# First pass of a graph layer: b_in as rows, weights' peaks ahead, degrees behind tile 0, keys' maximum spread in the drain

## The chip, the cores and the metric

The kernel runs on one core of a Trainium2 chip. The metric is the device time of one execution in microseconds (us). Five engines work from lists of their own, in order: PE (matrix multiplies), DVE (vector), ACT (scalar), POOL (GpSimd) and SP, which here only issues transfers. They wait for each other through semaphores (`wait_ge`), and transfers (DMAs) run beside them.

## What is computed

For 10,000 nodes of 512 features and 2,500 edges: a normalisation, a graph convolution, a sliced attention over all nodes, and a small mixture of experts. What the change touches is this part:

```python
xn = layernorm(x)                                    # 10000 x 512
deg = segment_sum(ones, dst) + 1                     # a histogram of the edges' targets
dinv = rsqrt(deg)                                    # scales every row of h
h = xn @ W_gnn                                       # a row of the result gets h * dinv * dinv, and messages
x_mid = xn @ W_in + b_in                             # 8 heads of 64
q = softmax(x_mid @ Wq, over the slices)
k = softmax(x_mid @ Wk, over the 10000 nodes)        # needs the maximum of each column of the keys
```

## The kernel before

The nodes are 79 tiles of 128 rows (the last has 16). `first_pass` makes, tile by tile, the normalised rows as two half-precision parts, transposes them by DMA, and multiplies them with the weights: twelve products for `h` (L733) and twelve for queries and keys (L747), 512 columns each. The weights `W_in` and `Wq`, `Wk` are folded ahead of it into one matrix and are, like `W_gnn`, split into a high and a low half. `second_pass` turns the keys into softmax weights and sums over nodes, `fold` prepares the last weights, `third_pass` makes the output. Between passes all engines meet.

The order on each engine is written out by hand: a prologue of single instructions, and then `over_tiles`, which in step s calls each stage with tile s plus its offset (a stage with offset -2 works on tile s-2). Ahead of the first tile's products stands this chain of set-up:

- The peaks: DVE takes the largest magnitude of `b_in`, `Wq`/`Wk`, `W_in` and `W_gnn` (L525, L528, L531, L538); PE gathers the four and spreads them; DVE makes a power of two of each bound, the weights' scales (`wscale`, L564). High halves on ACT (L700) and low halves on DVE (L570) wait for these.
- The edges: loaded as rows, turned by PE (L795), decoded on DVE to target row and tile number (L513 to L521; `codes_ok`); one-hot rows on POOL (L415) and DVE (`hot_hi`, L534); PE counts with 20 products (L817); one added (L576), a square root on ACT (L715), a reciprocal with one Newton step on DVE (L594 to L602: `dinv`), and `hcoef` (L604), with which ACT scales the rows of `h` (L666).
- The bias row: PE spreads `b_in` (`bcolB`) over `Wq`/`Wk` (L823), DVE splits it, PE adds it as one product (L768), DVE keeps it (L608, L609).
- Tiles 0 and 1: row sums on ACT, `rstd` on POOL (L348, L352, L357), two normalisations on ACT (L639, L644), the low half on DVE (`low_half`, L433).

SP's list holds, in step s: the transposing load of tile s+1 (L316), the store of the halves of tile s+2 (L322), the stores of `h` and of the node's row of tile s (L303, L306), and the load of tile s+5. So the transpose of tile 2 stands behind the store of tile 0's row, which waits for `y_ok`, set by `self_loop` on DVE (L494).

At the end of the pass POOL still fetches `dinv` for the edges' targets, 128 at a time: `gather_dinv` (L378, L381) and `keep_dinv` (L390), both with offset -4. The second pass begins with the keys' maximum: PE transposes the running column maximum (L1089), DVE reduces it (L961) and widens it (L964), PE multiplies (L1094), and DVE copies the result, now in all partitions (L966). Then it subtracts it tile by tile (L973), and compares edges' targets (L992) with a row of targets that SP loads (L173).

Of the kernel before, what the change touches and what calls it, by code (L numbers as in the profile page):

```python
# [28 lines left out]
ALU = mybir.AluOpType  # L29
# [8 lines left out]
P = 128  # L38
# [143 lines left out]
def first_pass(nc, keep, f, x, src, dst, W_gnn, W_in, b_in, Wq, Wk, x16_table, h_table, y_table, dinv_table):  # L182


    with ExitStack() as st:
# [15 lines left out]
        index = m.sb("a_index", [P, 1], I32)  # L201
        dinv_rows = m.sb("a_dinv_rows", [P, 1])
# [29 lines left out]
        bcol = a.sb("p_bcol", [P, PAIRS])  # L232
# [27 lines left out]
        (win_in, wg_in, bd_in, bcol_in, edges_in, dinv_out, spare_out) = (  # L260
            m.sem("p_" + n) for n in ("win_in", "wg_in", "bd_in", "bcol_in", "edges_in", "dinv_out", "spare_out"))
# [29 lines left out]
        with nc.Block() as block:  # L291
# [50 lines left out]
            def _(pool):  # L342
# [81 lines left out]
                hot_rows(14, ETILES)  # L424
                over_tiles(pool, U, [(3, rstd, 2), (-2, normalise_q), (-4, gather_dinv), (-4, keep_dinv)])

            @block.vector
            def _(dve):
# [63 lines left out]
                def self_loop(t):  # L492
# [14 lines left out]
                own.do(nc.vector.tensor_copy(keep.spare[:], spare_i[:]))  # L507
                dve.wait_ge(edges_in, 64)
                nc.vector.tensor_copy(edgesf[:], edges[:]).then_inc(edgesf_ok, 1)
                own.settle()  # L510

                dve.wait_ge(edges_ps, 2)
                own.do(nc.vector.tensor_copy(keep.src[:], ps_q[:, 1, 0:ETILES]))  # L513
                own.do(nc.vector.tensor_copy(keep.dst[:], ps_q[:, 1, ETILES:2 * ETILES]))
                own.do(nc.vector.tensor_copy(keep.dstf[:], ps_q[:, 1, ETILES:2 * ETILES]))
# [6 lines left out]
                dve.wait_ge(bcol_in, 16)  # L522
                nc.vector.tensor_copy(bcolB[:], bcol[:].unsqueeze(2).to_broadcast([P, PAIRS, 64])
                                      ).then_inc(bcolB_ok, 1)
                nc.vector.tensor_reduce(peak[:, 2:3], bcol[:], AX.X, ALU.max, apply_absolute_value=True  # L525
                                        ).then_inc(peaks_ok, 1)
                dve.wait_ge(bd_in, 64)
                nc.vector.tensor_reduce(peak[:, 3:4], bd[:].rearrange("p q h s -> p (q h s)"), AX.X, ALU.max,  # L528
                                        apply_absolute_value=True).then_inc(peaks_ok, 1)
                dve.wait_ge(win_in, 16)  # L530
                nc.vector.tensor_reduce(peak[:, 0:1], win[:], AX.XY, ALU.max, apply_absolute_value=True  # L531
                                        ).then_inc(peaks_ok, 1)
                dve.wait_ge(codes_ok, 1)
                nc.vector.tensor_tensor(hot_hi[:], iota[:, 0:TILES].unsqueeze(1).to_broadcast([P, ETILES, TILES]),  # L534
                                        partf[:, 1, :].unsqueeze(2).to_broadcast([P, ETILES, TILES]),
                                        ALU.is_equal).then_inc(hot_hi_ok, 1)
                dve.wait_ge(wg_in, 16)
                nc.vector.tensor_reduce(peak[:, 1:2], wg[:], AX.XY, ALU.max, apply_absolute_value=True  # L538
                                        ).then_inc(peaks_ok, 1)

                dve.wait_ge(peaks_ps, 1)
                own.do(nc.vector.tensor_reduce(peaks[:], ps_q[0:4, 1, 0:P], AX.X, ALU.max))
# [4 lines left out]
                low_half(Tile(0))  # L547
# [1387 lines left out]
```

## Time and profile before

| | us |
|---|---|
| median of 3 runs | 1085.7 (1083.98 to 1087.49) |
| the profiled execution | 1086.32 |
| its span, first to last instruction | 1084.4 |
| PE busy | 997.0 (92%) |
| DVE busy | 810.3 (75%) |
| ACT busy | 722.9 (67%) |
| POOL busy | 576.9 (53%) |

The profile page shows for each engine how long it was busy in the span. An average of 92% does not say what a change in one stage is worth: for that the stretch of the trace is read in which the change lies, and which wait ends last there. Times below are counted from the first instruction. A row of the timeline gives the start, the duration, the engine, the line, the operation, the tensor written and those read, and in brackets how long the engine had stood idle and what released it. All set-up tensors share one buffer, so they bear one name there, `k_logits`; the line tells them apart.

### The profile page before, as it was taken

What the parts mean: (1) busy time and instruction counts of PE and PEld (TensorE: products, weight loads), DVE (VectorE), ACT (ScalarE), POOL (GpSimd) and SP (SyncE); (2) the same over time, 40 slices, a digit from 0 to 9 for tenths busy, and PEclk for the clock granted to TensorE, in tenths of its full rate; (3) what the DMA queues carried; (4) which work ended last, traced back from release to release, by engine and by line L of the source; (5) the groups of instructions that cost most, each with busy time, mean ns of one, the idle gap of its engine ahead of it and who ended that gap; (6) DMA issues with size and microseconds to landing.
All of it is one profiled execution on the core that took longest, in us unless ns stands there. A gap on an engine that the chain in (4) does not pass through costs nothing. (4 is left out here: it accounts for less than half of the span.)

```text
span 1084.4 us, 22250 instructions
## 1 busy us (share of the span) xinstructions
PE 997.0 (92%) x5586; PEld 549.4 (51%) x5586; DVE 810.3 (75%) x2125; ACT 722.9 (67%) x1601; POOL 576.9 (53%) x1063
## 2 busy tenths in 40 slices
PE   3899999999999999959999767999999998999973
PEld 3444444444444444424444343666666665666651
DVE  4777777777777777745565473589999987999987
ACT  3877777777777777535555324777777776777752
POOL 6244443443343334234444302678878886888793
PEclk8899999999999999969999978999999999999998
DMA  4588889888888888639988842223333323233112
GB/s 157 153 240 242 245 246 240 243 246 242 244 243 243 243 242 243 173 124 243 232 226 233 185 140 80 60 84 112 103 113 99 118 99 98 97 116 98 70 60 88
DMA packets 181018, 183.33 MB, mean 169 GB/s; under 512 B 101567, under 2 KB 104340, under 8 KB 180940
## 3 DMA queue, kind: packets, MB, share of 16 engines
q1 hardware_dynamic: 174848, 171.86, 53.0%
q0 software_dynamic: 5120, 10.50, 4.6%
q8 instruction: 29, 0.48, 0.2%
q14 instruction: 49, 0.40, 0.1%
q10 hardware_dynamic: 972, 0.10, 0.1%
HBM read 74.13 MB, written 87.47 MB: 149 GB/s over the span
## 5 line engine op out<-in xcount | busy, mean ns | idle before, releaser
L733 PE MATMUL ap_h<-w_hi,a_xT 128*128 128x512 f16 x632 | 189.8, 382 | 2.4 <-DMA a_xT<-a_x 2.4
L747 PE MATMUL ap_qk<-w_hi,a_xT 128*128 128x512 f16 x632 | 188.4, 380 | 0.0
L363 POOL TENSOR_TENSOR a_q<-a_q,a_total 128x256 f32<-128x256 f32 x79 | 54.5, 690 | 139.2 <-DVE a_total L484 139.2
L1575 PE MATMUL cp_z<-k_logits 128*128 128x264 f16 x948 | 120.7, 278 | 0.0
L733 PE MATMUL ap_h<-w_lo,a_xT 128*128 128x512 f16 x316 | 120.6, 382 | 0.0
L747 PE MATMUL ap_qk<-w_lo,a_xT 128*128 128x512 f16 x316 | 119.8, 379 | 0.0
L1606 PE MATMUL cp_o<-k_logits 128*128 128x512 f16 x474 | 115.9, 381 | 0.0
L1554 PE MATMUL cp_a<-k_logits,qT_hi 128*128 128x512 f16 x316 | 108.5, 387 | 7.7 <-PEq L1227 7.7
L1848 POOL TENSOR_TENSOR k_logits<-k_logits 128x512 f32<-128x512 f32 x79 | 108.8, 1378 | 1.6 <-ACT c_x L1695 1.5
L1107 PE MATMUL bp_g<-b_x,b_k_hi 128*128 128x512 f16 (+1 forms) x316 | 94.8, 381 | 7.9 <-DVE b_k_lo L982 7.8
L733 PEld LDWEIGHTS ap_h<-w_hi,a_xT 128*128 128x128 f16 x632 | 61.8, 98 | 78.2 <-DMA a_xT<-a_x 3.2
L1575 PEld LDWEIGHTS cp_z<-k_logits 128*128 128x128 f16 x948 | 93.3, 98 | 14.2
L747 PEld LDWEIGHTS ap_qk<-w_hi,a_xT 128*128 128x128 f16 x632 | 62.0, 98 | 58.0 <-issue 0.8
L1673 DVE SCALAR_TENSOR_TENSOR c_x<-c_x,c_mean,k_logits 128x512 f32<-128x512 f32 x79 | 80.7, 1021 | 4.4 <-issue 2.6
L650 ACT ACTIVATE a_q<-a_q,unscale 128x256 f32<-128x256 f32 x79 | 40.1, 507 | 61.3 <-DVE a_q L471 61.3
L1060 ACT ACTIVATE b_k<-b_k,b_ln_act 128x256 f32<-128x256 f32 (+1 forms) x79 | 39.6, 502 | 47.2 <-DVE b_k L973 47.2
L1621 DVE SCALAR_TENSOR_TENSOR k_logits<-cp_a,m_unscale,c_y 128x512 f32<-128x512 f32 x79 | 59.2, 749 | 15.4 <-PE cp_a L1554 7.3
L1606 PEld LDWEIGHTS cp_o<-k_logits 128*128 128x128 f16 x474 | 46.5, 98 | 47.6 <-issue 0.3
L441 DVE TENSOR_TENSOR a_q<-ap_qk,g 128x256 f32<-128x256 f32 x79 | 33.5, 424 | 48.1 <-PE ap_qk L747 48.0
L1703 ACT ACTIVATE k_logits<-k_logits,c_sum 128x512 f16<-128x512 f32 x79 | 56.9, 720 | 15.8 <-DVE k_logits L1621 15.8
L348 POOL TENSOR_SCALAR a_var<-a_ssq 128x1 f32<-128x1 f32 x79 | 15.0, 190 | 97.9 <-ACT ap_square L631 96.4
L1666 DVE SCALAR_TENSOR_TENSOR c_x<-cp_o,c_o_scale,c_x 128x512 f32<-128x512 f32 x79 | 59.0, 747 | 9.2 <-PE cp_o L1606 6.6
(287 smaller groups left out, 2488.1 us busy)
## 6 DMA issues: line engine op xcount, KB each, us to landing
a_x<-in_x SPq DMA_DIRECT2D x78, 256.0 KB, 2.9
x_table<-a_x SPq DMA_DIRECT2D x78, 256.0 KB, 2.1
y_table<-a_x SPq DMA_DIRECT2D x78, 256.0 KB, 2.0
b_x<-x_table SPq DMA_DIRECT2D x78, 256.0 KB, 4.4
c_y<-y_table SPq DMA_DIRECT2D x78, 256.0 KB, 2.7
out_x<-k_logits SPq DMA_DIRECT2D x78, 256.0 KB, 2.0
h_table<-a_h SPq DMA_DIRECT2D x39, 256.0 KB, 2.0
h_table<-g SPq DMA_DIRECT2D x39, 256.0 KB, 2.0
```

What stands on the lines that cost most here:

```text
L363: nc.gpsimd.tensor_tensor(heads(qb[:, q, :]), heads(qb[:, q, :]), total[:, t.slot(R), :].unsqueeze(2).to_broadcast([P, HEADS, SLICE]), ALU ...
L733: last = nc.tensor.matmul(ps_h[:, b, :], xT[:, b, half, k * P:(k + 1) * P], ws[:, k, D:2 * D], start=(k == 0 and n == 0), stop=(k == KD - ...
L747: last = nc.tensor.matmul(ps_qk[:, b, :], xT[:, b, half, k * P:(k + 1) * P], ws[:, k, 0:D], start=(k == 0 and n == 0), stop=(k == KD - 1 a ...
L1107: last = nc.tensor.matmul(ps_g[:, c, :], ks[:, cols], part, start=(t.j is None and t.base == 0 and n == 0), stop=(t.j is None and t.base = ...
L1554: last = nc.tensor.matmul(ps_a[:, b, :], qs[:, t.n, c * P:(c + 1) * P], ms[:, c, :], start=(c == 0 and n == 0), stop=(c == 1 and n == 2))
L1575: last = nc.tensor.matmul(ps_z[:, 0:ZC], xs[:, b, k * P:(k + 1) * P], ws[:, k, :], start=False, stop=(k == KD - 1 and n == 2))
L1606: last = nc.tensor.matmul(ps_o[:, b, :], hs[:, b, c * P:(c + 1) * P], ws[:, c, :], start=False, stop=(c == 1 and n == 2))
L1621: nc.vector.scalar_tensor_tensor(x1[:, q, :], ps_a[:, b, :], f.m_unscale[:], yb[:, t.slot(Y), :], ALU.mult, ALU.add, accum_out=sum1[:, q:q ...
L1666: nc.vector.scalar_tensor_tensor(x2[:, q, :], ps_o[:, b, :], o_scale[:, q:q + 1], x2[:, q, :], ALU.mult, ALU.add, accum_out=sum2[:, q:q + ...
L1673: nc.vector.scalar_tensor_tensor(x2[:, q, :], x2[:, q, :], mean2[:, q:q + 1], f.gain[:], ALU.subtract, ALU.mult).then_inc(sem["gained_ok"], 1)
L1703: nc.scalar.activation(square[:, 0], x1[:, q, :], ACT.Square, bias=sum1[:, q:q + 1], scale=-float(D), accum_out=ssq1[:, q:q + 1]).then_inc ...
L1848: nc.gpsimd.tensor_tensor(x1[:, q, :], x1[:, q, :], f.offset[:], ALU.add).then_inc(sem["offset_ok"], 1)
```

## The change

1. `b_in` is loaded as four rows of 128 with the first transfer of ACT's queue, instead of as a column with the last; PE turns it with the edges, in the bank `square`.
2. The prologue's list on DVE has the peaks of the weights first and the decoding of the edges after them; `hot_hi` follows the weights' scale. The small results that PE hands over move to the banks `square` and `xn`, so ACT's sums of tile 0 wait for `codes_ok` and its normalisation for `wscale_ok`.
3. Tile 0's `rstd` stands behind 4 one-hot rows on POOL instead of 8; ACT makes one high half ahead of normalising tile 0 and five behind it; six low halves on DVE stand ahead of tile 1's `low_half`.
4. The count of the edges stands behind tile 0's products and the bias row on PE; what hangs on it (one added, square root, `inverse_roots`, the kept bias row) moves into the steps of tile 0.
5. `gather_dinv` and `keep_dinv` go from offset -4 to -2.
6. The keys' maximum is spread in the last steps of the first pass (`key_max`, `key_tops`, `key_max_everywhere`, `key_max_rows`), into banks and tensors of that pass; the second pass no longer does it.

```diff
-                hot_rows(0, 8)
+                hot_rows(0, 4)
                 rstd(Tile(0))
-                hot_rows(8, 14)
+                hot_rows(4, 10)
                 rstd(Tile(1))
...
-                over_tiles(pool, U, [(3, rstd, 2), (-2, normalise_q), (-4, gather_dinv), (-4, keep_dinv)])
+                over_tiles(pool, U, [(3, rstd, 2), (-2, normalise_q), (-2, gather_dinv), (-2, keep_dinv)])
...
+                dve.wait_ge(win_in, 16)
+                nc.vector.tensor_reduce(peak[:, 0:1], win[:], AX.XY, ALU.max, apply_absolute_value=True
+                                        ).then_inc(peaks_ok, 1)
                 dve.wait_ge(edges_in, 64)
                 nc.vector.tensor_copy(edgesf[:], edges[:]).then_inc(edgesf_ok, 1)
...
-                low_half(Tile(0))
                 dve.wait_ge(bounds_ps, 1)
...
-                low_weights(0, KD)
-                dve.wait_ge(deg_ps, 1)
-                nc.vector.tensor_scalar(deg[:], ps_q[:, 0, 0:TILES], 1.0, None, ALU.add).then_inc(deg_ok, 1)
+                dve.wait_ge(codes_ok, 1)
+                nc.vector.tensor_tensor(hot_hi[:], iota[:, 0:TILES].unsqueeze(1).to_broadcast([P, ETILES, TILES]),
...
+                low_half(Tile(0))
+                low_weights(0, KD + 2)
                 low_half(Tile(1))
-                low_weights(KD, 3 * KD)
+                low_weights(KD + 2, 3 * KD)
...
+                over_tiles(dve, U, [(-1, bias_q), (-1, bias_k), (-1, row_max), (-1, less_max), (1, degrees),
+                                    (2, low_half, 2), (-2, totals), (-2, reciprocals), (-1, column_max),
+                                    (0, inverse_roots), (0, bias_rows), (0, self_loop), (-3, low_q), (-2, key_tops),
+                                    (-3, key_max_rows)])
...
+                act.dma_start(brows[:], b_in.rearrange("(j p) -> j p", p=P)).then_inc(brows_in, 16)
                 act.wait_ge(filled, 3)
...
-                act.dma_start(bcol[:], b_in.rearrange("(j p) -> p j", p=P), allow_slow_non_contiguous=True
...
+                high_weights(0, 1)
+                halve(Tile(0))
+                high_weights(1, KD + 2)
                 halve(Tile(1))
-                high_weights(KD, 3 * KD)
-                act.wait_ge(deg_ok, 1)
-                nc.scalar.activation(root[:], deg[:], ACT.Sqrt).then_inc(root_ok, 1)
+                high_weights(KD + 2, 3 * KD)
...
                 over_tiles(pe, U, [(0, h_product), (-3, q_transposes), (0, qk_product), (0, bias_row),
-                                   (0, dinv_transpose)])
+                                   (0, degree_products), (0, dinv_transpose), (-2, key_max),
+                                   (-3, key_max_everywhere)])
...
+                def key_tops(t):
+                    if t.j is None and t.base == TILES - 1:
+                        dve.wait_ge(kT_ps, 1)
+                        nc.vector.tensor_reduce(kcol[:], ps_h[:, 1, 0:QC].rearrange("p (c n) -> p c n", c=2), AX.X,
+                                                ALU.max).then_inc(kcol_ok, 1)
...
-                dve.wait_ge(kT_ps, 1)
-                nc.vector.tensor_reduce(kcol[:], ps_k[:, 0, 0:QC].rearrange("p (c n) -> p c n", c=2), AX.X, ALU.max
```

Three places in the engines' lists, with the semaphores that each row waits for.

DVE in the prologue. Before, the two large peaks have `hot_hi` (128x1580) between them, and tile 0's low half stands behind the spreading of the peaks:

```order
L531 TENSOR_REDUCE k_logits<-k_logits 128x1 [waits p_win_in]
L534 TENSOR_TENSOR k_logits<-k_logits 128x1580 [waits p_codes_ok]
L538 TENSOR_REDUCE k_logits<-k_logits 128x1 [waits p_wg_in]
L542 TENSOR_REDUCE k_logits<-ap_q 4x1 [waits p_peaks_ps]
L545 TENSOR_SCALAR k_logits<-ident,k_logits 4x4 [waits p_dve_own,p_ident_ok]
L433 TENSOR_TENSOR a_x<-ap_xn,a_x 128x512 [waits a_x_hi_ok,a_xn_ok]
```

Now, from the last steps of the weights' scale on:

```order
L560 RECIPROCAL k_logits<-k_logits 128x2 [waits p_dve_own]
L561 TENSOR_SCALAR unscale<-k_logits 128x2
L563 TENSOR_SCALAR k_logits<-k_logits 128x2 [waits p_dve_own]
L574 TENSOR_TENSOR k_logits<-k_logits 128x1580 [waits p_codes_ok,p_wscale_ok]
L437 TENSOR_TENSOR a_x<-ap_xn,a_x 128x512 [waits a_x_hi_ok,a_xn_ok]
L569 SCALAR_TENSOR_TENSOR w_lo<-k_logits,w_hi 128x512 [waits p_w_hi_ok] x4
L569 SCALAR_TENSOR_TENSOR w_lo<-ap_h,k_logits,w_hi 128x256 [waits p_w_hi_ok] x2
```

`hot_hi` has moved behind the scale (L563) and stands directly ahead of tile 0's low half and of the weights' low halves.

PE around tile 0's products. Before, the 20 counting products (128x79) stand ahead of the bias row's and of tile 0's:

```order
L787 MATMUL ap_qk<-k_logits 128x128 x2
L817 MATMUL ap_q<-k_logits 128x79 [waits p_hot_lo_ok,p_hot_hi_ok]
L817 MATMUL ap_q<-k_logits 128x79 x19
L823 MATMUL ap_q<-k_logits 64x128 [waits p_deg_ok,p_bcolB_ok]
L823 MATMUL ap_q<-k_logits 64x128 x3
L733 MATMUL ap_h<-w_hi,a_xT 128x512 [waits p_w_lo_ok,p_w_hi_ok,a_xT_in0]
```

Now they stand between tile 0's last product and tile 1's first:

```order
L783 MATMUL ap_qk<-w_lo,a_xT 128x512
L804 MATMUL ap_q<-qT_lo 128x512 [waits p_bias16_ok]
L833 MATMUL ap_q<-k_logits 128x79 [waits p_hot_lo_ok,p_hot_hi_ok]
L833 MATMUL ap_q<-k_logits 128x79 x19
L769 MATMUL ap_h<-w_hi,a_xT 128x512 [waits a_xT_in1]
```

Everything that hangs on the count now comes after tile 0's 24 products and the bias row.

DVE at the end of the first pass and the head of the second. Before:

```order
L484 RECIPROCAL a_total<-a_total 128x8 [waits a_total_ok]
L488 SCALAR_TENSOR_TENSOR qT_lo<-ap_q,qT_hi 128x256 [waits a_qT_hi_ok] x2
L291 UNCONDITIONAL_BRANCH
L957 UNCONDITIONAL_BRANCH [waits barrier_Pool_Activation_PE_DVE_SP_release]
L959 MEMSET b_ln_act 128x1
L961 TENSOR_REDUCE b_kcol<-bp_k 128x2 [waits b_kT_ps]
L964 COPY b_kcolB<-b_kcol 128x256 [waits b_kcol_ok]
L966 COPY b_kmax_all<-bp_k 128x256 [waits b_kmax_ps]
L973 TENSOR_TENSOR b_k<-k_logits,b_kmax_all 128x256 [waits b_earlier_ok,b_kmax_ready]
L973 TENSOR_TENSOR b_k<-k_logits,b_kmax_all 128x256
L992 TENSOR_SCALAR b_same<-b_dstrow,dst_f 128x128 [waits b_dstrow_in]
```

Now:

```order
L488 RECIPROCAL a_total<-a_total 128x8 [waits a_total_ok]
L492 SCALAR_TENSOR_TENSOR qT_lo<-ap_q,qT_hi 128x256 [waits a_qT_hi_ok]
L629 TENSOR_REDUCE a_kcol<-ap_h 128x2 [waits a_kT_ps]
L632 COPY a_kcolB<-a_kcol 128x256 [waits a_kcol_ok]
L492 SCALAR_TENSOR_TENSOR qT_lo<-ap_q,qT_hi 128x256 [waits a_qT_hi_ok]
L638 COPY kmax<-ap_h 128x256 [waits a_kmax_ps]
L295 UNCONDITIONAL_BRANCH [waits a_kmax_all_ok]
L1014 UNCONDITIONAL_BRANCH [waits barrier_Pool_Activation_PE_DVE_SP_release]
L1016 MEMSET b_ln_act 128x1
L1021 TENSOR_TENSOR b_k<-k_logits,kmax 128x256 [waits b_earlier_ok]
L1021 TENSOR_TENSOR b_k<-k_logits,kmax 128x256
L1040 TENSOR_SCALAR b_same<-b_dstrow,dst_f 128x128 [waits b_dstrow_in]
```

The three steps of the keys' maximum have gone from behind the meeting of the engines to ahead of it; the row of targets (`b_same`, which waits for the load of `b_dstrow`) still stands ahead of the first low half of the keys.

## Rows read from the trace of the kernel before

**Rows 1.** Windows: length, busy us of PE, PEld, DVE, ACT, POOL, PEclk, DMA, GB/s.
```profile
45.00:100.00 55.00, 53.62 (x249) 25.25 (x250) 40.46 (x97) 41.84 (x90) 21.50 (x46) 0.97 0.84 243
100.00:200.00 100.00, 100.00 (x483) 48.04 (x481) 77.37 (x184) 78.36 (x170) 41.03 (x89) 1.00 0.89 245
```

**Rows 2.** Windows of 1 us: the granted clock (PEclk), third from the end.
```profile
33.00:34.00 1.00, 1.00 (x4) 0.32 (x3) 1.00 (x4) 0.99 (x4) 0.00 (x0) 0.52 0.75 133
...
47.00:48.00 1.00, 1.00 (x5) 0.41 (x4) 0.00 (x0) 0.62 (x2) 0.74 (x2) 0.80 1.02 322
...
51.00:52.00 1.00, 1.00 (x6) 0.50 (x5) 0.75 (x1) 0.97 (x4) 0.04 (x1) 0.99 0.38 137
```

**Rows 3.** DMA issues of 4.9 to 5.3 us: count, size, us to landing.
```profile
k_logits<-in_L_mix_Wk ACTq DMA_DIRECT2D x1, 8.0 KB, 6.2
```

**Rows 4.** Timeline of the set-up up to the weights' scale.
```profile
5.06 0.66 ACTq L687 DMA_DIRECT2D k_logits<-in_L_mix_Wk  x1
...
11.21 0.18 DVE L521 CAST k_logits<-k_logits 128x40 f32<-128x40 int32 x1
...
13.89 0.31 DVE L523 COPY k_logits<-k_logits 128x256 f32<-128x256 f32 x1 [2.49 <-DMA k_logits<-in_L_mix_b_in]
...
18.28 2.27 DVE L538 TENSOR_REDUCE k_logits<-k_logits 128x1 f32<-128x2048 f32 x1
...
23.24 0.16 DVE L549 COPY k_logits<-ap_q 128x4 f32<-128x4 f32 x1 [1.00 <-PE ap_q L811]
...
24.73 0.29 DVE L564 TENSOR_SCALAR k_logits<-k_logits 128x2 f32<-128x2 f32 x1
```

**Rows 5.** Timeline: hot_hi on DVE, two of POOL's powers, ACT's second normalisation.
```profile
16.57 1.79 DVE L534 TENSOR_TENSOR k_logits<-k_logits 128x1580 f16<-128x1580 f32 x1
16.75 2.04 POOL L352 TENSOR_TENSOR a_rs<-a_var,mhalf 128x1 f32<-128x1 f32 x1
...
19.98 0.80 ACT L644 ACTIVATE a_x<-a_x,a_shift,a_rs 128x512 f16<-128x512 f32 x1
...
23.07 0.57 POOL L352 TENSOR_TENSOR a_rs<-a_var,mhalf 128x1 f32<-128x1 f32 x1
```

**Rows 6.** Timeline from the low halves to tile 2's first product.
```profile
25.89 3.03 DVE L570 SCALAR_TENSOR_TENSOR w_lo<-k_logits,w_hi 128x512 f16<-128x512 f32 x4 [0.87 <-ACT w_hi L700]
...
28.09 1.49 PE L817 MATMUL ap_q<-k_logits 128*128 128x79 f16 x20 [2.88 <-POOL k_logits L415]
...
31.88 1.03 PE L733 MATMUL ap_h<-w_hi,a_xT 128*128 128x512 f16 x2
...
35.62 0.65 DVE L594 RECIPROCAL k_logits<-k_logits 128x79 f32<-128x79 f32 x1
...
37.37 0.26 DVE L604 TENSOR_SCALAR hcoef<-dinv,unscale 128x79 f32<-128x79 f32 x1
...
37.86 0.38 PE L747 MATMUL ap_qk<-w_lo,a_xT 128*128 128x512 f16 x1
...
40.06 0.74 DVE L494 SCALAR_TENSOR_TENSOR a_x<-a_h,dinv,a_x 128x512 f32<-128x512 f32 x1
...
46.31 0.60 PE L733 MATMUL ap_h<-w_hi,a_xT 128*128 128x512 f16 x2 [2.35 <-DMA a_xT<-a_x]
```

**Rows 7.** Timeline of the drain and the head of the second pass.
```profile
466.89 0.44 PE L761 MATMUL ap_q<-ident,a_q 128*128 128x128 f32 x2 [2.81 <-POOL a_q L363]
...
469.23 0.42 DVE L488 SCALAR_TENSOR_TENSOR qT_lo<-ap_q,qT_hi 128x256 f16<-128x256 f32 x1 [1.02 <-ACT qT_hi L655]
471.72 0.18 POOL L390 COPY dst_dinv<-a_dinv_rows 128x1 f32<-128x1 f32 x1 [1.81 <-DMA a_dinv_rows<-dinv_table,a_index]
...
473.92 0.66 PE L1089 MATMUL bp_k<-ident,kmax 128*128 128x128 f32 x2 [5.14 <-PEq L291]
...
476.69 0.42 DVE L966 COPY b_kmax_all<-bp_k 128x256 f32<-128x256 f32 x1 [1.31 <-PE bp_k L1094]
...
478.12 0.32 DVE L992 TENSOR_SCALAR b_same<-b_dstrow,dst_f 128x128 f32<-128x128 int32 x1 [0.22 <-DMA b_dstrow<-in_dst]
```

More of the change, by code:

```diff
@@ L521, in _ @@
                 nc.vector.tensor_copy(partf[:], part[:]).then_inc(codes_ok, 1)
[L522 to L539, printed above, removed]
                 dve.wait_ge(peaks_ps, 1)
-                own.do(nc.vector.tensor_reduce(peaks[:], ps_q[0:4, 1, 0:P], AX.X, ALU.max))
+                own.do(nc.vector.tensor_reduce(peaks[:], xn[0:4, 0:P], AX.X, ALU.max))
                 dve.wait_ge(ident_ok, 1)
@@ new lines, in inverse_roots @@
+                def inverse_roots(t):
+                    if not (t.j is None and t.base == 0):
+                        return
+                    dve.wait_ge(root_ok, 1)
+                    own.do(nc.vector.reciprocal(root[:], root[:]))
+                    own.settle()
+                    own.do(nc.vector.tensor_tensor(error[:], root[:], root[:], ALU.mult))
+                    own.settle()
+                    own.do(nc.vector.tensor_tensor(error[:], error[:], deg[:], ALU.mult))
+                    own.settle()
+                    own.do(nc.vector.tensor_scalar(error[:], error[:], -0.5, 1.5, ALU.mult, ALU.add))
+                    own.settle()
+                    nc.vector.tensor_tensor(keep.dinv[:], root[:], error[:], ALU.mult).then_inc(dinv_ok, 1)
+                    dve.wait_ge(dinv_ok, 1)
+                    nc.vector.tensor_scalar(keep.hcoef[:], keep.dinv[:], keep.unscale[:, 1:2], None, ALU.mult
+                                            ).then_inc(hcoef_ok, 1)
@@ L620, in total_x @@
                     act.wait_ge(x_in[q], 16 * (t.uses(X) + 1))
+                    if t.j is None and t.base == 0:
+                        act.wait_ge(codes_ok, 1)
                     if t.base >= 1:
@@ L790, in qk_weights, with degree_products @@
                         last.then_inc(wqk_ps, 1)
+                def degree_products(t):
+                    if t.j is None and t.base == 0:
+                        pe.wait_ge(hot_hi_ok, 1)
+                        pe.wait_ge(hot_lo_ok, ETILES)
+                        for j in range(ETILES):
+                            last = nc.tensor.matmul(ps_q[:, 1, 0:TILES], hot_lo[:, j, :], hot_hi[:, j, :],
+                                                    start=(j == 0), stop=(j == ETILES - 1))
+                        last.then_inc(deg_ps, 1)
@@ new lines, in key_max, with key_max_everywhere @@
+                def key_max(t):
+                    if not (t.j is None and t.base == TILES - 1):
+                        return
+                    pe.wait_ge(kmax_ok, TILES)
+                    pe.wait_ge(h_ok, TILES)
+                    for c in range(2):
+                        last = nc.tensor.transpose(ps_h[:, 1, c * P:(c + 1) * P], keep.kmax[:, c * P:(c + 1) * P],
+                                                   keep.ident[:])
+                    last.then_inc(kT_ps, 1)
+                def key_max_everywhere(t):
+                    if not (t.j is None and t.base == TILES - 1):
+                        return
+                    pe.wait_ge(kcolB_ok, 1)
+                    for c in range(2):
+                        last = nc.tensor.matmul(ps_h[:, 0, c * P:(c + 1) * P], kcolB[:, c, :], keep.ident[:],
+                                                start=True, stop=True)
+                    last.then_inc(kmax_ps, 1)
@@ L1087, in _ @@
             def _(pe):
-                for c in range(2):
-                    last = nc.tensor.transpose(ps_k[:, 0, c * P:(c + 1) * P], keep.kmax[:, c * P:(c + 1) * P],
-                                               keep.ident[:])
-                last.then_inc(kT_ps, 1)
-                pe.wait_ge(kcolB_ok, 1)
-                for c in range(2):
-                    last = nc.tensor.matmul(ps_k[:, 1, c * P:(c + 1) * P], kcolB[:, c, :], keep.ident[:],
-                                            start=True, stop=True)
-                last.then_inc(kmax_ps, 1)
                 def products(t):
```

135 lines of the change are left out of this document (68 added, 67 removed).

## The prediction

> **What bounds the kernel now.** I read the windows by stage first. Away from its edges the first pass has PE busy all the time at full clock, 483 instructions in 100 us, which is 26 in 5.4 us, one tile [rows 1]. So nothing that the other engines do inside the pass is worth anything; only when PE gets into this stream and when the next pass follows it counts. The window from 45 us misses 1.4 us of PE, and the timeline has it in one piece at its start: tile 2's first product, at 46.31, waited 2.35 us for its transposed load [rows 1, 6]. After that PE never waits again. So the prologue is worth what it moves this product, not what it moves tile 0's, at 31.88 [rows 6]. The second thing to see is the clock. PE ran at half its rate until 33.9, and again from 47.6 to 51.0: it fell 3.6 us after PE had gone idle at 43.96 and came back 4.7 us after PE had started again [rows 2, 6]. A stretch at half costs half its length. The third place is the boundary: the last arrival there is POOL, whose `keep_dinv` waits 1.81 us for a gather and ends at 471.90, while DVE is done at 469.65; the next pass starts 2.0 us later, at 473.92 [rows 7].
>
> **The prologue, up to the weights' scale.** Before, DVE stood 2.49 us for the column of `b_in`, and the scale was ready at 25.02 [rows 4]. As rows `b_in` no longer sets anything; its transfer is issued while ACT would wait for POOL's memsets, so it displaces nothing. Late next is `Wq`/`Wk`, which lands at 5.06 + 6.2 = 11.3 [rows 3, 4]. Behind it come its own peak (taken as 0.2), the peak of `W_gnn` (2.27), `bcolB` (0.31) and seven decoding operations in three dependent groups (0.18 each, about 0.9 together) [rows 4]: `codes_ok` at 14.9. PE gathers and spreads the peaks meanwhile; I take 1.1 for that and the small DVE steps of it, and the dependent chain that follows, from 23.24 to 25.02, takes 1.8 [rows 4]: scale at 17.8, 7.2 us earlier.
>
> **From the scale to tile 0's first product.** `hot_hi` now stands here, 1.79 us: 17.8 to 19.6. On POOL eight one-hot rows and the variance lay between 11.4 and tile 0's power at 16.75 [rows 4, 5], some 0.63 a row; behind four of them the power comes at about 17.7, so the two meet. Before, the power that ran beside `hot_hi` took 2.04 us and ended 0.43 behind it; the next one took 0.57 [rows 5]. I take the row in which the same two met: power done at 20.0, shift at 20.5 (at 19.1 with the short one). The Trainium skill says in "SBUF — State Buffer", section "Who interferes with whom", that a VectorE instruction with two SBUF inputs contends with a GpSimd instruction that reads SBUF, and that issue order decides which of them blocks fully. The 2.04 us agree with it. By that rule a power that starts first gains nothing either, since `hot_hi` then waits for it and the shift for `hot_hi`; only a shift ahead of `hot_hi` would, which wants POOL 1 us earlier than I have it, and the sum would then be 1.5 lower.
>
> Two normalisations on ACT at 0.8 (to 22.1) [rows 5], the low half (taken as a wide low weight, 0.75), four wide low weights (3.03) and two of half width (0.8 together) bring tile 0's first product to 26.6, 5.3 us earlier than 31.88 [rows 6]. The high halves that they need are made by ACT beside them, which DVE followed by 0.87 before [rows 6].
>
> **From there to tile 2.** Tile 0's 24 products take 5.0 at full rate [rows 1]. PE has been idle for some 7 us by then, so I take 4.7 us at half, 2.35 lost, as after 46.31 [rows 2, 6]; the ends are none (5.0) and all (10.0). They end at 34.0; before, the last ended at 38.24 [rows 6]. Now comes what the move costs: behind the bias row (0.6) stand the 20 counting products, 1.49 at half rate [rows 6]. At full rate half of that is the lower end, and I take it, as the clock should be back: 35.4. Adding one takes 0.25. DVE's list then has tile 2's low half (0.7), and only then the inverse root, whose chain took from 35.62 to 37.63, 2.0; ACT's scaling of `h` and the bias rows 0.9; the self loop 0.74 [rows 6]. `y_ok` of tile 0 comes at 35.4 + 0.25 + 0.7 + 2.0 + 0.9 + 0.75 = 40.0, against 40.80. Before, the count lay ahead of tile 0's products and its chain was over before the bias row was. So of 5.3 us gained at the first product 1.4 go to the clock and some 3.1 to this chain, and 0.8 are left.
>
> Who waits for that: DVE stands at `degrees` with tile 2's low half and all of tile 0's epilogue queued behind it, and SP's transpose of tile 2 stands behind the store that waits for `y_ok`. From `y_ok` to tile 2's first product were 46.31 - 40.80 = 5.5 us of store, load, transpose and landing [rows 6]; SP's list has not changed. Tile 2 starts at 45.5. PE, done with tile 1 by about 40.8, has then been idle for 4.7 us instead of 2.35, so the clock should fall before tile 2 starts and not 1.3 us into it: 2.35 lost instead of 1.7. Prologue in all: -0.8 + 0.65, **about -0.1 us**. Its ends: 1.5 better if the power gets through before `hot_hi`, 2.2 better if the clock stays up in one stretch; 3.4 worse if both of the tile's product groups and the count run at half.
>
> **The drain.** The gather of the last 128 targets is issued two steps earlier, so its 1.81 us wait goes, and POOL is done with its last `normalise_q`, about 468.2. Late next is the keys' maximum. From the first transpose to the copy it took 473.92 to 477.11, 3.2 us, at half clock [rows 7]. PE transposes it behind tile 77's queries, from 467.35 [rows 7]; one low half of the queries stands ahead of the reduction on DVE, 0.15 more: it ends at 470.7. With 2.0 for the meeting the second pass starts at 472.7: **-1.2 us** (ends: 0 if the chain takes 1.2 longer among the queries, -2.2 if it costs nothing beyond DVE's 469.65).
>
> **The head of the second pass.** 3.2 us of chain are gone there, but DVE waited 0.22 us behind it for the row of targets, which landed 4.2 us after the pass began [rows 7]. That load starts no earlier. The keys' first low half stands behind the comparison with it, and PE's first product behind the low half. So of 3.2 us at most 0.22 come through; I take 0. The ends are -0.2 and +0.2; the copied maximum is read from SBUF as before.
>
> **Other edits.** Inside the pass the same work runs beside a saturated PE: nothing. `gather_dinv` waits for `dinv_table` two steps earlier than before, with `rstd` and `normalise_q` queued behind it; POOL is busy 41% there [rows 1], and two steps are 10.8 us of slack that it had, of which none need be lost: 0, and a few us for one time if the table is late, since PE would then wait for `rstd`.
>
> **Sum:** -0.1 - 1.2 - 0 = -1.3 us. The profiled execution took 1086.32, span 1084.4; it would take 1085.0. It lies 0.6 above the median of the three runs, so against the median, 1085.7, the time is 1084.4.
>
> **Rivals.**
> *It all comes through.* PE streams from tile 0 on (-5.3), the second pass starts its products as much earlier as its chain was long (-3.2), the drain gives -1.2: 1076. For it speaks that each removed wait is real [rows 4, 7]; against it the transpose of tile 2 behind `y_ok` and the row of targets [rows 6, 7]. Chance 0.05.
> *The prologue runs freely.* The power escapes `hot_hi` (-1.5), or the clock holds in one of the stretches (-2.2), or both: 1082.9 to 1080.7. For it: the two instructions meet by only some tenths of a us, and one clock stretch depends on 1 us more or less of idling; against it rows 5. Chance 0.20.
> *The count on the critical path.* The clock stays at half through all of tile 0 (10.0 instead of 7.35) and through the count (0.75 more): `y_ok` comes at 43.4, 2.6 us later than before, tile 2 with it, and the 0.65 of the second half stretch on top: +3.3 - 1.2 = 1087.8. This is slower than before from the point on where tile 0's products and the count take 1.3 us more than I have them. For it: before, tile 0's first products up to 33.9 ran at half although PE had worked ahead of them [rows 2]. Chance 0.15.
> *Nothing comes at the boundary either* (the chain among the queries ends when POOL ended before): 1085.6. Chance 0.12.
> My forecast, 1083 to 1086 on its own, has the remaining 0.48.
>
> **How the numbers follow.** Differences within 0.3%, 3.3 us, are about what a measurement of this kernel can tell from no change, so faster means below 1082.4. All of the first rival and some 0.14 of the second lie there: 0.19. Slower, over 1089.0, needs the third with the spread of the runs (1.5 us) on top: 0.08. The rest, 0.73, is the same. The range leaves out the first rival, the last part of the second and the tail of the third: 1081.2 to 1088.2.
>
> **What would show it.** Right, step by step: the weights' scale at about 18 us; POOL's first power in the pass near 2 us long; tile 0's first product at 26 to 27, and the count behind it; tile 2's first product with a wait of some 5 us for its transposed load, at 45 to 46; then no wait; in the drain DVE last, 1 us earlier than POOL was; in the second pass a wait of some 2.5 us on DVE for the row of targets, and PE's first product as long after the pass's start as before. Wrong would be: tile 2's first product before 43 or after 48, the clock at full through tile 0, the meeting still waiting for POOL, or the row of targets landing sooner once the chain is gone.

## The result, and the profile after

| | before | changed |
|---|---|---|
| median, us | 1086.47 (8 runs) | 1081.77 (8 runs) |
| the profiled execution | 1086.32 | 1081.44 |
| its span | 1084.4 | 1079.7 |

The ratio is 0.9958, with a 95% interval from 0.9938 to 0.9978: faster by 4.7 us, between 2.4 and 6.7. The forecast was 1084.4, no measurable change; the time lies in its range, 2.6 us below it.

The set-up after the change, from the timeline (answering to [rows 4 to 6]):

```profile
17.52 0.19 DVE L563 TENSOR_SCALAR k_logits<-k_logits 128x2 f32<-128x2 f32 x1
17.75 1.80 DVE L574 TENSOR_TENSOR k_logits<-k_logits 128x1580 f16<-128x1580 f32 x1
...
17.78 1.83 POOL L352 TENSOR_SCALAR a_var<-a_ssq 128x1 f32<-128x1 f32 x1
19.69 0.58 POOL L356 TENSOR_TENSOR a_rs<-a_var,mhalf 128x1 f32<-128x1 f32 x1
20.44 0.27 POOL L361 TENSOR_SCALAR a_shift<-a_sums,a_rs 128x1 f32<-128x1 f32 x1 [0.17 <-POOL a_rs L356]
...
26.96 1.01 PE L769 MATMUL ap_h<-w_hi,a_xT 128*128 128x512 f16 x2 [7.84 <-DVE w_lo L569]
...
35.08 0.94 PE L833 MATMUL ap_q<-k_logits 128*128 128x79 f16 x20
...
39.81 0.75 DVE L498 SCALAR_TENSOR_TENSOR a_x<-a_h,dinv,a_x 128x512 f32<-128x512 f32 x1 [0.16 <-ACT a_h L700]
...
45.36 0.69 PE L769 MATMUL ap_h<-w_hi,a_xT 128*128 128x512 f16 x2 [4.06 <-DMA a_xT<-a_x]
...
52.24 0.59 PE L769 MATMUL ap_h<-w_hi,a_xT 128*128 128x512 f16 x2
```

The scale is ready at 17.71 instead of 25.02, tile 0 starts at 26.96 instead of 31.88, and tile 2 only at 45.36 instead of 46.31: of 4.9 us gained at the start one is left two tiles later. PE again waits for tile 2's transposed load, now 4.06 us. The clock, in windows of 1 us (third number from the end; 1.00 is 2.4 GHz, 0.50 is 1.2 GHz), answering to [rows 2]:

```profile
31.00:32.00 1.00, 1.00 (x3) 0.30 (x2) 0.97 (x3) 0.91 (x3) 1.00 (x2) 0.50 0.59 110
32.00:33.00 1.00, 1.00 (x6) 0.49 (x5) 0.97 (x3) 0.97 (x4) 0.80 (x3) 0.95 0.00 0
...
45.00:46.00 1.00, 0.64 (x3) 0.36 (x4) 1.00 (x2) 0.97 (x3) 0.00 (x0) 0.87 0.58 219
...
49.00:50.00 1.00, 1.00 (x6) 0.39 (x4) 0.96 (x4) 0.15 (x1) 0.08 (x1) 0.92 1.72 116
```

It was back 5.1 us after tile 0's first product (at 32.1), stayed at 2.4 GHz through the count, and fell again at 45.7, just behind tile 2's start, until 49.1. The drain and the head of the second pass, answering to [rows 7]:

```profile
466.85 0.18 POOL L394 COPY dst_dinv<-a_dinv_rows 128x1 f32<-128x1 f32 x1
469.31 0.42 DVE L638 COPY kmax<-ap_h 128x256 f32<-128x256 f32 x1 [0.79 <-PE ap_h L854]
470.24 0.10 POOL L963 MEMSET b_ones<- 128x1 f16 x1 [3.20 <-POOLq L295]
470.30 0.06 DVE L1016 MEMSET b_ln_act<- 128x1 f32 x1 [0.56 <-PEq L295]
474.46 0.37 DVE L1040 TENSOR_SCALAR b_same<-b_dstrow,dst_f 128x128 f32<-128x128 int32 x1 [2.83 <-DMA b_dstrow<-in_dst]
475.84 1.01 PE L1145 MATMUL bp_g<-b_x,b_k_hi 128*128 128x512 f16 x2 [6.57 <-DVE b_k_lo L1030]
```

DVE is last in the drain (the end of the pass, behind PE's last products), at 469.73, and the second pass starts 0.51 us behind it; before, it started 1.98 us behind POOL. At the head DVE waits 2.83 us for the row of targets, and PE's first product comes 5.60 us behind the start, as before (5.62).

### The profile page after: what moved, and what is told of

It is laid out like the page before. It is cut to its first block and busy times, and to the rows that moved or that the text cites. A ratio compares the mean times of both kernels' runs of the same rounds, so it can differ in the third digit from the quotient of the medians.

```text
span 1079.7 us, 22255 instructions
## 1 busy us (share of the span) xinstructions
PE 993.7 (92%) x5587; PEld 547.5 (51%) x5587; DVE 810.5 (75%) x2125; ACT 723.2 (67%) x1601; POOL 578.6 (54%) x1063
## 5 line engine op out<-in xcount | busy, mean ns | idle before, releaser
L997 POOL DMA_INDIRECT y_table<-b_msg,b_dst_at x20 | 33.2, 1660 | 63.3 <-DMA y_table<-b_msg,b_dst_at 59.3
L352 POOL TENSOR_SCALAR a_var<-a_ssq 128x1 f32<-128x1 f32 x79 | 17.3, 219 | 92.8 <-ACT ap_square L663 90.9
```

## The experiments

Landmarks of the profiled executions (us from the first instruction), and the medians with the 95% interval of the ratio to the kernel before (before: 1085.7 to 1085.9 beside these runs, 1086.5 beside the changed kernel). Tile 0 and tile 3 are PE's first products of these tiles. The medians are of 10 runs, 8 for the changed kernel, 6 for a_head_targets, and only 4 for a_targets_later and a_all:

| kernel | tile 0 | tile 3 | 2nd pass starts | PE's 1st product there | median, ratio |
|---|---|---|---|---|---|
| before | 31.88 | 53.19 | 473.88 | 479.50 | |
| changed | 26.96 | 52.24 | 470.24 | 475.84 | 1081.77, 0.9938 to 0.9978 |
| a_again | 26.70 | 51.29 | 468.54 | 474.43 | 1081.57, 0.9942 to 0.9981 |
| b_gather | 32.19 | 53.13 | 469.88 | 475.48 | 1084.30, 0.9968 to 1.0011 |
| a_kmax_head | 26.49 | 51.89 | 468.60 | 474.20 | 1082.06, 0.9942 to 0.9987 |
| a_late_gather | 26.08 | 51.91 | 472.72 | 478.30 | 1085.76, 0.9980 to 1.0035 |
| a_early_T | 27.20 | 46.45 | 467.05 | 472.37 | 1079.11, 0.9917 to 0.9966 |
| b_early_T | 31.84 | 48.86 | 471.91 | 477.51 | 1083.80, 0.9957 to 1.0008 |
| a_hot_later | 25.04 | 51.17 | 468.63 | 474.05 | 1082.15, 0.9949 to 0.9985 |
| a_targets_later | 26.43 | 51.83 | 469.51 | 472.49 | 1076.56, 0.9893 to 0.9953 |
| a_head_targets | 26.40 | 52.34 | 469.03 | 474.63 | 1077.97, 0.9893 to 0.9949 |
| a_all | 25.00 | 45.91 | 466.45 | 469.42 | 1075.96, 0.9875 to 0.9942 |
| a_best | 24.75 | 45.66 | 467.38 | 470.35 | 1081.56, 0.9943 to 0.9978 |

**How firm one execution is: a_again.** The changed kernel, unedited.

> The changed kernel itself once more, beside the two others. What the landmarks do between two executions: pass start (470.24 before), PE's first product in the second pass 5.60 behind it, length of the second pass and of what follows. By all theories 4 to 5 us below before. If stages that the change doesn't touch (the 603.8 us from the second pass's first product to the end) differ by over 1 us from the first execution, a single profile says nothing on gains of that size there.

In its second execution the second pass started 1.7 us earlier, and what follows PE's first product in the second pass took 603.4 us (603.9 in the first one). In the drain the clock fell at 467.3 instead of 465.6 (0.65 and 0.79 granted in those windows of 1 us), so PE's four products for the maximum took 0.79 us and not 1.23; tile 3 was 0.95 earlier. PE's first product in the second pass came 5.89 us behind the start, not 5.60. A landmark of a single execution is thus good to 1 to 2 us, and a wait that ends with a transfer to some tenths.

**The meeting: b_gather, a_late_gather, a_kmax_head.**

```diff
-                over_tiles(pool, U, [(3, rstd, 2), (-2, normalise_q), (-4, gather_dinv), (-4, keep_dinv)])
+                over_tiles(pool, U, [(3, rstd, 2), (-2, normalise_q), (-2, gather_dinv), (-2, keep_dinv)])
```

> Kernel before with one edit: the fetch of dinv for the edges' targets and its copy go from offset -4 to -2; prologue and keys' maximum stay. Theory A (POOL needs some 2.0 us after its last instruction to reach the meeting, the others 0.5): POOL's last copy ends near 468.2, DVE's last low half at 469.65, so the second pass starts at 470.2 instead of 473.9 (-3.7), PE's first product there stays 5.6 us behind the start, and the whole time falls by 3.7 us: this one edit is the whole gain at the boundary. Theory P (my prediction: the meeting takes 2.0 us behind whoever is last): start at 469.65 + 2.0 = 471.7, -2.2 us.

The timeline of b_gather:

```profile
467.73 0.18 POOL L390 COPY dst_dinv<-a_dinv_rows 128x1 f32<-128x1 f32 x1
468.98 0.42 DVE L488 SCALAR_TENSOR_TENSOR qT_lo<-ap_q,qT_hi 128x256 f16<-128x256 f32 x1 [0.77 <-ACT qT_hi L655]
469.88 0.10 POOL L906 MEMSET b_ones<- 128x1 f16 x1 [1.97 <-POOLq L291]
469.94 0.06 DVE L959 MEMSET b_ln_act<- 128x1 f32 x1 [0.54 <-PEq L291]
```

POOL's copy ends at 467.91 and DVE's last instruction at 469.40; the pass starts 1.97 us behind the one and 0.48 behind the other. Theory A had 470.2, theory P 471.7; A holds against P. Taken alone this run doesn't tell POOL from DVE, as both times end together; a_late_gather does, where DVE is done 3.45 us ahead. The line alone gives 4.0 us at the start and at PE's first product; of the whole time the runs show 1.4, with an interval from 3.5 faster to 1.2 slower, so a part is lost behind it.

a_late_gather is the same line turned round (-2 to -4) on the changed kernel.

> Changed kernel with the fetch of dinv put back to offset -4 (part 5 undone; prologue and keys' maximum in the drain stay). Theories A and P: POOL is last again, its copy ends near 470.8 (before: 471.90, less the 1.1 that the first pass has gained), and the meeting takes 2.0 us again: start near 472.8 instead of 470.24, time 2.5 us over that of the changed kernel. Theory C (the meeting became short because of the keys' maximum in the drain, not because POOL is early): start near 471.3, 1.1 us over.

```profile
468.85 0.42 DVE L638 COPY kmax<-ap_h 128x256 f32<-128x256 f32 x1 [0.53 <-PE ap_h L854]
470.56 0.18 POOL L394 COPY dst_dinv<-a_dinv_rows 128x1 f32<-128x1 f32 x1 [1.98 <-DMA a_dinv_rows<-dinv_table,a_index]
472.72 0.10 POOL L963 MEMSET b_ones<- 128x1 f16 x1 [1.97 <-POOLq L295]
472.78 0.06 DVE L1016 MEMSET b_ln_act<- 128x1 f32 x1 [3.50 <-PEq L295]
```

Start at 472.72 (A and P: 472.8; C: 471.3). C falls: with the maximum in the drain but POOL late, the second pass starts 1.97 us behind POOL again. In the median the changed kernel's whole gain is gone (1085.76 beside 1085.71), though the start is still 1.2 us earlier than before; the interval leaves room for 2.2 us.

a_kmax_head undoes part 6 alone: on DVE and PE the steps of the maximum leave the drain and stand at the head of the second pass, as in the kernel before.

```diff
-                                    (0, inverse_roots), (0, bias_rows), (0, self_loop), (-3, low_q), (-2, key_tops),
-                                    (-3, key_max_rows)])
+                                    (0, inverse_roots), (0, bias_rows), (0, self_loop), (-3, low_q)])
```

> Changed kernel with the keys' maximum put back to the head of the second pass (part 6 undone; prologue and early gather stay). Theory A: DVE's last instruction of the first pass ends near 468.5, POOL's copy near 467.0, so the start is at 469.0 instead of 470.24; at the head the chain of 3.2 us runs beside the load of the row of targets (4.2 us), so PE's first product again comes 5.6 us behind the start, near 474.7 instead of 475.84: part 6 costs 1.2 us and this kernel is about 1.2 us faster than the changed one (some 5.9 below before). Theory P (2.0 us behind the last): start 470.5, first product 476.1, 0.3 slower than the changed one. Rival D (the chain at the head does hold the second pass up by itself): first product over 7 us behind the start, some 1.5 us slower than the changed one.

```profile
466.44 0.18 POOL L394 COPY dst_dinv<-a_dinv_rows 128x1 f32<-128x1 f32 x1
467.69 0.42 DVE L492 SCALAR_TENSOR_TENSOR qT_lo<-ap_q,qT_hi 128x256 f16<-128x256 f32 x1 [1.01 <-ACT qT_hi L688]
468.60 0.10 POOL L964 MEMSET b_ones<- 128x1 f16 x1 [1.97 <-POOLq L295]
474.20 1.01 PE L1165 MATMUL bp_g<-b_x,b_k_hi 128*128 128x512 f16 x2 [2.84 <-DVE b_k_lo L1040]
```

POOL's copy ended at 466.62, the pass started at 468.60 (1.98 later, and 0.49 behind DVE), PE's first product came 5.60 us behind the start: theory A, with 1.6 us gained at that product against the changed kernel's first execution and 0.2 against its second. D falls. The medians don't differ. So, as far as these runs tell, part 6 brought nothing, and the boundary's gain is part 5's.

**The row of targets: a_targets_later, a_head_targets.**

```diff
-                load_target_row(sp, 0, dst, dstrow, dstrow_in, False, same_ok, False)
-                over_tiles(sp, X, [(3, load_targets), (7, load)])
+                load(Tile(0))
+                load_target_row(sp, 0, dst, dstrow, dstrow_in, False, same_ok, False)
+                over_tiles(sp, X, [(3, load_targets), (7, load, 1)])
...
-                over_tiles(dve, X, [(3, less_max), (1, low_k), (2, same_target), (2, find_earlier),
-                                    (1, distance_to_spare), (1, distance_if_before), (0, target_or_spare),
-                                    (0, keep_target)])
+                over_tiles(dve, X, [(3, less_max), (1, low_k), (1, same_target), (1, find_earlier),
+                                    (0, distance_to_spare), (0, distance_if_before), (-1, target_or_spare),
+                                    (-1, keep_target)])
```

> Changed kernel with the second pass's first low half of the keys no longer behind the row of targets: on DVE the work on edges goes one step later, and SP issues the first load of x ahead of the row of targets. Theory T (the row of targets holds the head of the pass, and behind it stands the first load of x, 4.7 us from issue to landing): the wait of 2.8 us on DVE for the row goes or moves behind the first low half, PE's first product comes 4.7 to 4.9 us behind the start instead of 5.60: -0.8 us, no more. Rival U (the keys' chain had held the head, and taking it out was worth its 3.2 us once the row is out of the way): first product 3 us or less behind the start.

```profile
469.52 0.36 SPq L944 DMA_DIRECT2D b_x<-x_table  x1
469.93 0.42 SPq L173 DMA_DIRECT2D b_dstrow<-in_dst  x1
471.92 0.43 DVE L1031 TENSOR_TENSOR b_k_lo<-b_k,b_k_hi 128x256 f16<-128x256 f32 x1 [0.67 <-ACT b_k_hi L1116]
472.49 1.01 PE L1146 MATMUL bp_g<-b_x,b_k_hi 128*128 128x512 f16 x2 [3.94 <-DVE b_k_lo L1031]
473.44 0.29 DVE L1041 TENSOR_SCALAR b_same<-b_dstrow,dst_f 128x128 f32<-128x128 int32 x1 [1.09 <-DMA b_dstrow<-in_dst]
```

PE's first product comes 2.98 us behind the start: U, and not my T. The first load of x, issued first, was there within 2.97 us of its issue; the 4.7 us were those of the first two loads behind the row (median). The time falls by 9.2 us against before, and not only at the head. The waits of PE in the changed kernel between 476 and 615 (us in all, times, longest) have

```profile
PE bp_g L1145 <- DVE b_k_lo L1030: 10.1, 6, 6.6
```

of which 6.6 is the wait at the head; the other 3.5 us are gone here as well. The fetched rows of `h` are now waited for longer, though: the same stretch has

```profile
PE bp_e L1163 <- DMA b_hsrc<-h_table,b_src_at: 5.4, 6, 1.8
PE bp_e L1163 <- issue: 1.5, 2, 1.1
```

6.9 us together, where the changed kernel had 4.7. From PE's first product to the start of `fold` the second pass takes 146.2 us instead of 148.1 and, in the second execution, 147.5. So only 1.3 to 1.9 us of the gain lie there. Which of the two edits carries how much wasn't tried.

a_head_targets has both these edits and the maximum at the head.

> Changed kernel with the keys' maximum back at the head of the second pass, and there the edges' work one step later with the first load of x ahead. Theory U' (once the row of targets is out of the way the keys' chain holds the head): start near 468.6 as with the keys' maximum at the head alone, copy of the maximum 3.2 us behind it, first low half 1.8 later, PE's first product 5.1 us behind the start, at 473.7, that is 1.2 us later than with the maximum in the drain (472.49): then part 6 pays 1.2 us only together with the other edit. Rival V (the loads hold the head in any case): first product 3.0 to 4 us behind the start, 472.5 or earlier, and part 6 pays in neither kernel.

```profile
469.03 0.10 POOL L965 MEMSET b_ones<- 128x1 f16 x1 [1.97 <-POOLq L295]
471.83 0.42 DVE L1025 COPY b_kmax_all<-bp_k 128x256 f32<-128x256 f32 x1 [1.31 <-PE bp_k L1153]
474.06 0.43 DVE L1041 TENSOR_TENSOR b_k_lo<-b_k,b_k_hi 128x256 f16<-128x256 f32 x1 [0.64 <-ACT b_k_hi L1126]
474.63 1.01 PE L1166 MATMUL bp_g<-b_x,b_k_hi 128*128 128x512 f16 x2 [2.83 <-DVE b_k_lo L1041]
```

Again 5.60 us (U' had 5.1), now with no wait for the row: V falls. Two covers of the same length lay over each other; taking either away alone gives nothing at the head, both give 2.6. In the medians the two kernels are 1.4 us apart, within their intervals. That a_head_targets is 4 us below a_kmax_head the edit doesn't explain: start, first product and length of the second pass are alike (150.1 and 149.9 us). In the profiled executions the difference lies in the third pass (424.8 us against 429.2), whose code is the same; why stays open.

**SP's list: a_early_T, b_early_T.**

```diff
-                over_tiles(sp, U, [(1, transpose), (2, store_halves), (0, store), (5, load, 5)])
+                over_tiles(sp, U, [(2, transpose), (2, store_halves), (0, store), (5, load, 5)])
```

> Changed kernel with one more edit: in SP's list the transposing load stands at offset 2 instead of 1, so that tile 2's is issued ahead of the store of tile 0's row that waits for y_ok. Theory S (SP's order alone holds tile 2): its low half ends at 37.0, the transposing load takes the 3.8 us from issue to PE seen before (41.59 to 45.36), so tile 2's first product comes at 41 to 41.3, right behind tile 1, the clock doesn't fall a second time, and tile 3's first product comes near 47.2 instead of 52.24: 5 us less, some 9 to 10 below before. Rival R (the load itself or tile 2's low half is what is late): tile 2 at 43 or later, PE still idle for 2 us and more, at most 2.5 us gained.

> Kernel before with the one edit in SP's list (transposing load at offset 2). Theory S: PE's wait of 2.35 us ahead of tile 2 goes and with it the second stretch at half clock (1.7 lost), so tile 3's first product comes at about 49 instead of 53.2, some 3 us later than in the changed kernel with the same edit (46.45), because there tile 0 starts 4.7 us earlier: only with this edit does the new prologue bring that much. At most 1.5 us of PE waiting for tile 0's queries further on. Time 3 to 4 us below before. Rival: the order in SP's list matters only where the count stands behind tile 0, so here tile 2 still waits 2 us.

The timeline of a_early_T:

```profile
40.40 0.38 PE L783 MATMUL ap_qk<-w_lo,a_xT 128*128 128x512 f16 x1
40.73 0.59 PE L769 MATMUL ap_h<-w_hi,a_xT 128*128 128x512 f16 x2
46.45 0.60 PE L769 MATMUL ap_h<-w_hi,a_xT 128*128 128x512 f16 x2 [0.38 <-DMA a_xT<-a_x]
50.52 0.44 PE L797 MATMUL ap_q<-ident,a_q 128*128 128x128 f32 x2 [1.30 <-POOL a_q L367]
```

Tile 2 follows tile 1 without a gap, no second stretch at half clock comes, tile 3 starts at 46.45, 0.8 us earlier than S had it. Then 1.30 and 0.48 us go to waits for the queries of tiles 0 and 1, and of 5.8 us 3.2 are left where the second pass starts (both against the first execution). On the kernel before, tile 3 starts at 48.86 (S: 49), and 2.0 arrive. In the medians a_early_T is 6.6 us below before (S: 9 to 10) and b_early_T 2.0, with no change inside its interval (S: 3 to 4). With this edit the new prologue is worth 2.4 us at tile 3, without it 1 to 1.9: SP's order held part of it back, as the prediction had it.

**hot_hi beside POOL: a_hot_later.** On DVE:

```diff
-                dve.wait_ge(codes_ok, 1)
-                nc.vector.tensor_tensor(hot_hi[:], iota[:, 0:TILES].unsqueeze(1).to_broadcast([P, ETILES, TILES]),
...
                 low_half(Tile(0))
...
                         ALU.mult, ALU.subtract).then_inc(bias16_ok, 1)
+                dve.wait_ge(codes_ok, 1)
+                nc.vector.tensor_tensor(hot_hi[:], iota[:, 0:TILES].unsqueeze(1).to_broadcast([P, ETILES, TILES]),
```

> Changed kernel with hot_hi moved from behind the weights' scale to the end of DVE's prologue (behind the split of the bias row). Theory B (hot_hi on DVE blocks POOL's variance of tile 0, which took 1.83 us beside it and 0.27 elsewhere): the variance is short, tile 0's shift is done near 19.2 instead of 20.7, tile 0's first product comes 1.5 earlier, near 25.4; the count needs hot_hi only at 33 to 35, so the rest follows and y_ok of tile 0 and tile 2's first product come up to 1.5 earlier (43.9), unless the clock differs. Rival B' (the variance is slow for a reason of POOL's own, as the first small operation behind the one-hot rows): it stays near 1.8 us and tile 0's first product near 27.

```profile
17.50 0.19 POOL L352 TENSOR_SCALAR a_var<-a_ssq 128x1 f32<-128x1 f32 x1
...
25.04 1.01 PE L769 MATMUL ap_h<-w_hi,a_xT 128*128 128x512 f16 x2 [6.19 <-DVE w_lo L569]
...
31.16 1.80 DVE L591 TENSOR_TENSOR k_logits<-k_logits 128x1580 f16<-128x1580 f32 x1
...
31.19 1.91 POOL L361 TENSOR_SCALAR a_shift<-a_sums,a_rs 128x1 f32<-128x1 f32 x1 [0.17 <-ACT ap_square L663]
```

B holds: the variance takes 0.19 us, tile 0 starts at 25.04, and the block moves with hot_hi, to tile 2's shift. At tile 3 it is worth 1.1 us against one execution of the changed kernel and 0.1 against the other; the median is the changed kernel's.

**Together: a_all, a_best.** a_all has the edits of a_early_T, a_hot_later and a_targets_later; a_best has one more:

```diff
-                over_tiles(pe, X, [(0, products), (0, sum_edges)])
+                over_tiles(pe, X, [(0, products), (-1, sum_edges)])
```

> Changed kernel with three edits together: transposing load at offset 2, hot_hi at the end of DVE's prologue, edges' work one step later with the first load of x ahead in the second pass. By theories B, S and T: tile 0's first product near 25.5, tile 2 right behind tile 1 near 39.5, up to 2 us of PE waiting for the queries of tiles 0 and 1 behind tile 3's first product; second pass's first product some 5.5 to 6 us before that of the changed kernel (470), time 5 us below the changed kernel, 9 below before. Rival: what PE gains in the prologue is lost again waiting for tile 0's queries (POOL's normalisation, 1.7 us in the kernel with the first edit alone), and the time is that of the kernel with the first edit alone.

> The kernel with the three edits (early transposing load, hot_hi late, edges' work one step later with the first load of x ahead) and one more: in the second pass PE's sum over edges stands one tile later, since there it waited 2.21 us for the rows of h fetched by POOL. If PE could work on the next tile meanwhile: the wait goes, 2 us less, near 1074 (some 11 to 12 below before). Rival: the second tile's x or low half of the keys is no earlier than those rows, and nothing is gained.

a_all is, with a_targets_later, the fastest kernel measured, 9.8 us below before and some 6 below the changed one. Of its rival the wait came, as PE loses 1.3 us to tile 0's queries; the time, that of a_early_T (1079.1), did not. Beside a_targets_later, though, a_all gains only 0.6 us, inside the intervals, although its second pass starts 3.1 us earlier: from PE's first product to `fold` that pass took 150.1 us here and 146.2 there. The two edits of the prologue thus show no gain on top of that kernel. In a_best the waits of PE between 476 and 615 (us in all, times, longest) read

```profile
PE bp_g L1146 <- DVE b_k_lo L1031: 13.7, 19, 0.8
```

where a_all had

```profile
PE bp_e L1163 <- DMA b_hsrc<-h_table,b_src_at: 4.4, 7, 1.1
PE bp_e L1163 <- issue: 1.8, 1, 1.8
```

The wait for the fetched rows went, and one on DVE, twice as long, took its place; from PE's first product to `fold` the second pass took 156.8 us. That is the rival, and 5.6 us slower than a_all.

## Why the prediction was right and wrong

**The scale and tile 0: right, one instruction off.** Scale at 17.71 (17.8), shift at 20.71 (20.5), first product at 26.96 (26.6). It wasn't the power that hot_hi blocked but the variance ahead of it (1.83 us, the power 0.58), with the same end. a_hot_later showed the cause. The Trainium skill says in "SBUF — State Buffer", section "Who interferes with whom", that a VectorE instruction with two SBUF inputs contends with a GpSimd instruction that reads SBUF. The traces agree: beside `hot_hi` a small POOL operation took 1.83 and 1.91 us, and away from it the variance took 0.19.

**The chain behind the count: right.** `y_ok` of tile 0 at 40.56 (40.0; before 40.80), the count at full clock, the wait for tile 2's load 4.06 (4.7). a_early_T showed that SP's order makes it.

**The prologue's sum: wrong in two terms.** I had -0.1; tile 3 shows -0.95 and, in the second execution, -1.90, so the two executions differ by as much as the first one misses. From `y_ok` to tile 2 I kept 5.5 us; it took 4.80. Before, SP's list ran late there, with the store of tile 2's halves issued only at 40.17; now that store is out of the way at 37.04, and the transposing load follows `y_ok` by 1.03 instead of 1.49. And I added 0.65 for a second stretch at half clock of 4.7 us; it lasted 3.4 us (45.7 to 49.1), and in the second execution, where it began ahead of tile 2 (44.66), PE worked through 2.8 us of it: 1.7 and 1.4 lost, no more than before (47.6 to 51.0, 1.7 lost). With `y_ok` 0.56 late, -0.1 - 0.7 - 0.65 + 0.56 gives -0.9, the first execution's figure.

**The drain: the step that failed.** "With 2.0 for the meeting the second pass starts at 472.7: -1.2 us." The chain of the maximum was right: it ended at 469.73, 7.0 us behind PE's last product of the pass at 462.74 (6.8 worked out). But the 2.0 us were not the meeting's: they come behind POOL and not behind DVE, where they would have made it 471.7 and not 470.24. In before, b_early_T and a_late_gather POOL alone is last, and the pass starts 1.97 to 1.98 us behind its last instruction. In b_gather, a_kmax_head and a_head_targets those 1.97 to 1.98 us and 0.48 to 0.49 behind DVE end together. In the other seven profiles, where POOL has been done for 2.5 us and more, the pass starts 0.5 behind DVE. In the three with POOL alone last, its last copy had just waited for the gather; whether the 2 us follow POOL's work or that gather no run separates. [rows 7] showed POOL alone and could not tell the two apart; I gave the wait to whoever came last. The boundary gave 2.5 us (3.64 less the 1.13 by which the products ended earlier than before, at 463.87) instead of 1.2.

**The head: right, to the hundredth by luck.** 0, as 5.62 became 5.60; DVE's wait for the row 2.83 (2.5). With the chain at the head it is 5.60 to 5.62 in all five profiles. Where the row alone holds it, in the changed kernel twice, a_late_gather, a_early_T and a_hot_later, it varies from 5.32 to 5.89.

**What is not the change's.** Up to PE's first product in the second pass 3.7 us are gained; the span fell by 4.7. The rest lies behind the parts that the change touches. In the third pass before, in windows of 5 us (PE's busy time is the second number, the granted clock the third from the end):

```profile
905.00:910.00 5.00, 3.10 (x10) 1.26 (x11) 3.30 (x9) 1.52 (x3) 1.69 (x2) 0.78 0.24 74
910.00:915.00 5.00, 5.00 (x32) 3.12 (x31) 3.31 (x9) 2.91 (x8) 1.78 (x5) 0.88 0.20 76
```

and the same place after, where PE's pause comes some us earlier:

```profile
900.00:905.00 5.00, 1.83 (x12) 1.01 (x11) 2.64 (x4) 1.03 (x2) 3.10 (x4) 1.00 0.01 3
905.00:910.00 5.00, 5.00 (x35) 3.26 (x34) 4.55 (x15) 4.20 (x10) 1.55 (x4) 1.00 0.39 130
```

PE pauses 3.0 us before and 3.2 after; only before does the clock dip behind the pause (0.78 and 0.88). b_gather and a_late_gather have the dip too, a_again has not. The third pass gave 2.4 us here, of which the dip can be at most 1.7 (0.78 and 0.88 make 3.4 us at half clock), and the second took 1.2 back. What decides it stayed open.

**The rivals.** "The prologue runs freely" gives 1082.9 to 1080.7, where the time lies, but neither of its conditions came: something of POOL's was blocked, and the clock fell in both stretches. "It all comes through", "the count on the critical path" and "nothing at the boundary" fell. That I had this as no measurable change comes from the drain's term, half of what it was (1.3 us), and from the prologue's (0.9 in the first execution).

## What to carry to other kernels

At a meeting of engines, count for each engine its own time from its last instruction to the start beyond, not one figure for the meeting: the engine that seems early may be the last. Where a chain is taken from a pass's head, look for a second one of the same length beside it; and where a prologue gets faster, for the queue that orders the next load behind an old wait.

## What was not expected

From POOL's last instruction to the second pass are 1.97 to 1.98 us where POOL is last, from DVE's 0.5; why it is so for POOL wasn't tried. The first load of x was there in under 3 us when issued first, and the first two took 4.7 behind the row of targets. Untouched stages differed by as much as the change was worth: the third pass, with the same code, took 424.8 to 432.2 us in the profiled executions of these kernels.
